# Zero rows behind each expert's region, written during attention instead of at the start of the expert stage

## The chip, the cores and the metric

The kernel runs on one core of one Trainium2 chip. The metric is the device time in microseconds, the median of several runs. One more execution was recorded by the hardware profiler; the rows shown below are from it.

## The reference, cut to what matters

A stack of four residual steps over x of shape 16 x 256 x 256: cross attention to a context, then a block of causal attention with a mixture of experts, then a "depool" step, then a quantized matrix product. What concerns the change is the mixture of experts:

```python
gate_logits = nx @ gate_W
topk_vals, topk_idx = jax.lax.top_k(gate_logits, TOP_K)          # 2 of 8 experts for each token
...
for e in range(N_EXPERTS):
    h = jax.nn.gelu(jnp.einsum('bsd,fd->bsf', nx, fc1_w[e]) + fc1_b[e], approximate=False)
    y = jnp.einsum('bsf,df->bsd', h, fc2_w[e]) + fc2_b[e]
    moe_out = moe_out + y * dense_gates[..., e:e + 1]
```

There are 16 x 256 = 4096 tokens; each goes to 2 of 8 experts, so 8192 rows of 256 numbers go through an expert.

## The kernel before

The program has a set-up and three stages with a barrier of all engines between them: attention, experts, last stage. In each stage every engine runs its own list of instructions, and only semaphores (counters that a finished instruction or transfer raises) tie the lists together.

**Attention** works on one batch of 256 tokens at a time, in turns. In turn t three things are under way at once: cross attention of batch t (names with x), causal attention of batches t-1 and t-2 (names with c), and the routing of batch t-3. Turns 0 to 3 and 15 to 18 are written out, the turns between are one hardware loop. At the end of a batch's routing the GpSimd engine (POOL) scatters its normalized rows to a buffer `xs` in device memory, in `r_scatter` (L378): four indirect transfers of 128 rows each, to the places in `placeu` that VectorE (DVE) has worked out. `xs` has a region of 4352 rows for each expert, and rows fill a region from its start, so batch b writes nowhere behind row 256 (b+1) of any region.

SyncE (SP) issues the loads of attention: `load_ctx` for batch b brings `res` (the rows of x, 256 KB, L258), stores `uo` of the batch before (L262), and brings `ctxb` (the context, 512 KB, L263). `res` of batch b waits until DVE has taken the statistics of batch b-1 from its rows, the other two until the context of batch b-1 has been read. Before its loop SP also writes seven spare tiles of zeros from the SBUF tile `empty` (L277).

**The expert stage** takes the rows in 39 tiles of 256. A tile may reach behind the last row of a region, and those rows have to hold finite numbers, so the stage begins by writing 256 rows of zeros behind the end of each region (`pad`, L1235 and L1236): four transfers issued by SP and four by ScalarE (ACT), 256 KB each, from the tile `zeros`. Where a region ends is known only at run time, so DVE first writes the ends to `pad_u`, and SP and ACT read each from there. SP's list at the start of the stage: the first expert's weights in four parts of 512 KB into `wf`, `hf`, `hid_h` and `hid_l` (L1241), the bias `b1`, its four `pad` transfers, a wait for all eight (`s_padded`), a wait for DVE's table of tiles (`s_tab`), and then the tiles' rows into `xt` (L1250). TensorE (PE) turns a tile (L1410, into `pt`), DVE weighs it (`nf`, L1359), ACT and DVE split it in two bf16 parts (`nx_h`, `nx_l`), and the products begin (L1426). Meanwhile ACT and DVE split the first expert's weights in two bf16 parts, ACT the high ones (`w_h`, L1288), DVE the low ones (`w_l`, L1353); DVE does this behind the table and ahead of four small steps on `plug` (to L1382), and the weighing of the first tile stands behind those. POOL loads and splits the weights of experts 1 to 7 (L1270 to L1276).

Of the kernel before, what the change touches and what calls it, by code (L numbers as in the profile page):

```python
# [9 lines left out]
U32 = mybir.dt.uint32  # L10
# [4 lines left out]
P = 128  # L15
# [4 lines left out]
QT = S // P  # L20
# [82 lines left out]
def attention_phase(nc, io, keep, sem):  # L103
# [13 lines left out]
    with ExitStack() as ctx:  # L117
# [46 lines left out]
        ob = ctx.enter_context(nc.psum_tensor("ob", [P, 4, S], F32))  # L164

        s_load, s_ctx, s_set = sem("a_load"), sem("a_ctx"), sem("a_pool_setup")
        s_empty, s_x = sem("a_empty_rows"), sem("a_x")
        t_full, t_free = [sem(f"t_full{n}") for n in range(2)], [sem(f"t_free{n}") for n in range(2)]
        s1_full, s1_free = sem("s1_full"), sem("s1_free")
        s2_full = sem("s2_full")  # L170
# [82 lines left out]
        @block.sync  # L253
        def _(sp):
            def load_ctx(t, lag):
                passed(sp, XD0, "stats", t, lag, 1)

                sp.dma_start(res[:, TOK(t, lag), :], io["x"][bass.ds(t.b(lag), 1)].rearrange("o (t p) d -> p (o t) d", p=P)).then_inc(s_x, 16)  # L258
                passed(sp, XD0, "klo", t, lag, 1)
                passed(sp, XP1, "u", t, lag, 1)  # L260
                if t.ref - lag - 1 >= 0:
                    sp.dma_start(keep["u_d"][bass.ds(t.b(lag) - 1, 1)].rearrange("o (t p) d -> p (o t) d", p=P), uo[:]).then_inc(s_u, 16)  # L262
                sp.dma_start(ctxb[:], io["ctx"][bass.ds(t.b(lag), 1)].rearrange("o (t p) d -> p (o t) d", p=P)).then_inc(s_ctx, 16)  # L263

            load_ctx(Turn(0), 0)
            for dst, src in (
                (wqkv[:], io["wqkv"].rearrange("(k p) n -> p k n", p=P)),
                (wo[:], io["wo"].rearrange("(k p) n -> p k n", p=P)),
                (wgate[:], io["wgate"].rearrange("(k p) n -> p k n", p=P)),
            ):  # L270
                sp.dma_start(dst, src).then_inc(s_load, 16)
            load_ctx(Turn(1), 0)

            sp.wait_ge(s_set, 2)
            spare = NTILE - TOPK * B * S // SLOTS
            for n in range(spare):
                sp.dma_start(xs[E * REGION + n * SLOTS:E * REGION + (n + 1) * SLOTS, :].rearrange("(s p) d -> p s d", p=P),  # L277
                             empty[:].unsqueeze(1).broadcast_to((P, ST, D))).then_inc(s_empty, 16)
            with sp.Fori(2, B) as b:
                load_ctx(Turn(b, 2), 0)  # L280
            sp.wait_ge(XP1.sem, XP1.at("u", B - 1))
            sp.dma_start(keep["u_d"][B - 1:B].rearrange("o (t p) d -> p (o t) d", p=P), uo[:]).then_inc(s_u, 16)
            sp.wait_ge(s_empty, 16 * spare)
            sp.wait_ge(s_u, 16 * B)


        @block.gpsimd
        def _(pool):
# [83 lines left out]
            def r_scatter(t, lag):  # L372

                passed(pool, RD, "placeu", t, lag)
                for k in range(TOPK):
                    for tt in range(QT):
                        n = k * QT + tt
                        pool.indirect_dma_start(xs[:, :], bass.IndirectOffsetOnAxis(placeu[:, n:n + 1], 0), xh2[:, tt, :], None)\  # L378
                            .then_inc(s_rows, 16)
# [767 lines left out]
def expert_phase(nc, io, keep, sem):  # L1147
# [6 lines left out]
    NH = 4  # L1154
    CHUNK = F
    PARTS = (KD * F + FT * D) // CHUNK
    FILLED, TABLE = 1, 17
    PEEL, LAST = 3, 2
    with ExitStack() as ctx:
        def sb(name, shape, dt=F32):  # L1160
            return ctx.enter_context(nc.sbuf_tensor(name, shape, dt))
# [6 lines left out]
        fill, tiles_i, tiles, ends, starts = sb("region_fill", [P, E]), sb("tiles_i", [P, E], I32), sb("tiles", [P, E]), sb("tile_ends", [P, E]), sb("starts", [P, E + 1])  # L1168
        one8, shift = sb("one8", [P, E]), sb("shift", [P, E])
        ex, ex7, row = sb("ex", [1, NTILE]), sb("ex7", [1, NTILE], U32), sb("row", [1, NTILE])  # L1170
        row_u, pad_u = sb("row_u", [1, NTILE], U32), sb("pad_u", [1, E], U32)
        zeros = sb("zeros", [P, D])
        s_plug, s_plug_out = sem("plug_steps"), sem("plug_stored")
        xt = [sb(f"xt{n}", [P, ST, D]) for n in range(2)]
        nf = sb("nf", [P, KD, SLOTS])
# [8 lines left out]
        hb = [ctx.enter_context(nc.psum_tensor(f"hb{n}", [P, 512], F32)) for n in range(NH)]  # L1184
        yb = [ctx.enter_context(nc.psum_tensor(f"yb{n}", [P, 512], F32)) for n in range(ST)]

        s_b1, s_w, s_split, s_zero, s_padded = sem("b1_load"), sem("w_load"), sem("w_split"), sem("zeros_set"), sem("rows_padded")
        s_first, s_high0 = [sem(f"w_first{n}") for n in range(PARTS)], sem("w_first_high")
        s_eg, s_tab = sem("gate_exp"), sem("tile_table")
        s_xt, s_t, s_nf, s_nh, s_nl = [sem(f"x_tile{n}") for n in range(2)], sem("x_turned"), sem("x_weighed"), sem("x_high"), sem("x_low")  # L1190
# [36 lines left out]

        first = [wf[:], hf[:].rearrange("p k s -> p (k s)")] + [h[:].rearrange("p k s -> p (k s)").bitcast(F32) for h in hid]

        def pad(eng, experts):  # L1230

            eng.wait_ge(s_zero, 1)
            eng.wait_ge(s_tab, FILLED)
            for e in experts:
                r = eng.value_load(pad_u[0:1, e:e + 1], min_val=e * REGION, max_val=e * REGION + B * S)  # L1235
                eng.dma_start(rows_of(xs, r, SLOTS), zeros[:].unsqueeze(1).broadcast_to((P, ST, D))).then_inc(s_padded, 16)  # L1236

        @block.sync
        def _(sp):
            for n, (src, _) in enumerate(weight_parts(0)):  # L1240
                sp.dma_start(as_part(first[n], n), src).then_inc(s_first[n], 16)  # L1241
            sp.dma_start(b1[:], io["fc1b"]).then_inc(s_b1, 16)
            pad(sp, range(0, E // 2))
            sp.wait_ge(s_padded, 16 * E)
            sp.wait_ge(s_tab, TABLE)

            def load_x(j, n, h):
                r = sp.value_load(row_u[0:1, bass.ds(j, 1)], min_val=0, max_val=NROWS - SLOTS)
                wait(sp, s_t, j - 1)
                sp.dma_start(xt[n][:], rows_of(xs, r, SLOTS)).then_inc(s_xt[n], 16)  # L1250

            tiles_loop(sp, load_x)
            sp.wait_ge(s_plug, 4)
            sp.dma_start(keep["plug_d"][:, :], keep["plug"][0:B, :]).then_inc(s_plug_out, 16)
            sp.wait_ge(s_plug_out, 16)
            for n in range(2):
                sp.wait_ge(s_out[n], 16 * ((NTILE + 1 - n) // 2))

        @block.gpsimd
        def _(pool):  # L1260
            pool.memset(zeros[:], 0.0).then_inc(s_zero, 1)

            def split_weights(e):

                for n, (src, (high, low)) in enumerate(weight_parts(e)):
                    done = e * (2 * PARTS) + 2 * n
                    got = as_part(wf[:], n).unsqueeze(1)
                    pool.wait_ge(s_split, done)
                    pool.sem_inc(s_w_seen, 1)
                    pool.dma_start(as_part(wf[:], n), src).then_inc(s_w, 16)  # L1270
                    pool.wait_ge(s_w, (e - 1) * (16 * PARTS) + 16 * (n + 1))
                    pool.sem_inc(s_w_seen, 1)
                    pool.tensor_copy(high, got).then_inc(s_split, 1)
                    pool.wait_ge(s_split, done + 1)
                    pool.sem_inc(s_w_seen, 1)
                    pool.tensor_tensor(low, got, high, ALU.subtract).then_inc(s_split, 1)  # L1276

            split_weights(1)
            with pool.Fori(2, E) as e:
                split_weights(e)  # L1280

        @block.scalar
        def _(act):
            act.activation(eg[:], keep["gap"][:], ACT.Exp).then_inc(s_eg, 1)
            pad(act, range(E // 2, E))
            for n, (_, (high, _)) in enumerate(weight_parts(0)):
                act.wait_ge(s_first[n], 16)
                act.activation(high, as_part(first[n], n).unsqueeze(1), ACT.Copy).then_inc(s_high0, 1)  # L1288

            def x_high(j):  # L1290
                act.wait_ge(s_nf, j + 1)
                act.activation(nx[0][:], nf[:], ACT.Copy).then_inc(s_nh, 1)

            x_high(0)
            act.wait_ge(s_b1, 16)
            act.wait_ge(s_split, 2 * PARTS)
            act.wait_ge(s_tab, TABLE)

            def body(j, n, h):
                e = act.value_load(ex7[0:1, bass.ds(j, 1)], min_val=0, max_val=E - 1)  # L1300
                for f in range(FT):
                    act.wait_ge(s_h, j * FT + f + 1)
                    wait(act, s_lo, j * FT + f + 1 - NH)
                    act.activation(hf[:, f % NH, :], hb[f % NH][:, 0:SLOTS], ACT.Gelu, bias=b1[:, bass.ds(e * FT + f, 1)]).then_inc(s_gelu, 1)  # L1304
                if not isinstance(j, int) or j + 1 < NTILE:
                    x_high(j + 1)
                wait(act, s_out[n], h * 16)
                for k in range(ST):
                    act.wait_ge(s_y, j * ST + k + 1)
                    act.activation(yt[n][:, k, :], yb[k][:, 0:D], ACT.Copy).then_inc(s_yt, 1)  # L1310
                act.wait_ge(s_yt, j * ST + ST)
                act.dma_start(rows_of(ys, j * SLOTS, SLOTS), yt[n][:]).then_inc(s_out[n], 16)

            tiles_loop(act, body)

        @block.vector
        def _(v):
# [6 lines left out]
                v.wait_ge(s_tab, count[0])  # L1324


            after(v.tensor_copy(pad_u[:], base[0:1, :]))
            after(v.memset(one8[:], 1.0))
            after(v.tensor_tensor(fill[:], base[:], cf[:, CF_REG:CF_REG + E], ALU.subtract))
            after(v.tensor_scalar(tiles_i[:], fill[:], float(SLOTS - 1), None, ALU.add))  # L1330
# [485 lines left out]
```

## Time and profile before

| What | Value |
|---|---|
| Time, median of 3 runs | 1733.75 us (1731.26 to 1738.88) |
| Time of the profiled execution | 1729.99 us |
| Its span, first to last instruction | 1728.3 us |
| Mean granted TensorE clock in it | 0.898 |
| PE busy | 1431.3 us (83%) |
| DVE busy | 1112.0 us (64%) |
| ACT busy | 711.9 us (41%) |
| POOL busy | 542.6 us (31%) |

Attention fills the span up to about 1047 us, the experts up to about 1490 us, the last stage the rest. A busy share is an average over stages with different limits. A transfer has two times: its issue, which occupies the issuing engine's queue (SPq, ACTq, POOLq), and its landing, counted from the issue. A row of the timeline gives the start and the time it took in us, the engine, the line, the operation with out<-in, the count, and in brackets how long the engine had been idle and who released it.

### The profile page before, as it was taken

Reading aid. Unit: us, or ns where it says so; the run is one execution under the profiler, and the core shown is the slowest. Engines: PE = TensorE matmul, PEld = TensorE weight load, DVE = VectorE, ACT = ScalarE, POOL = GpSimd, SP = SyncE. Lnnn points to the kernel's source line nnn. Section 1 sums busy time; section 2 is a strip of 40 time slices with the busy share of each in tenths; the row PEclk is TensorE's granted clock in tenths of the full one; section 3 lists DMA queues with packets and bytes.
Section 4 is the critical chain, followed back from the end, with each engine's and each line's share of the span. In section 5 each row is a group of like instructions: output and inputs, shape, how many; then the busy total and the mean of one; then the engine's idle time right before and its main releaser. Section 6 shows DMA issues by size and latency. Waiting matters only on the chain. (4 is left out here: it accounts for less than half of the span.)

```text
span 1728.3 us, 40362 instructions
## 1 busy us (share of the span) xinstructions
PE 1431.3 (83%) x12368; PEld 928.8 (54%) x12385; DVE 1112.0 (64%) x2886; ACT 711.9 (41%) x1429; POOL 542.6 (31%) x653
## 2 busy tenths in 40 slices
PE   2788898888898888888888872999999999967775
PEld 1244444444444444444444432878888888855554
DVE  4576767767767767776666324666665555548887
ACT  1355445544454455454444222434344344412333
POOL 4221333322333233322331112454543000036662
PEclk9699889998989999999888755999999999978887
DMA  2200100100010001000000005333332111123332
GB/s 76 85 11 22 38 26 13 36 31 24 18 36 30 24 18 36 30 24 18 30 16 4 13 13 166 110 92 103 94 105 67 48 43 45 40 66 105 115 104 66
DMA packets 64492, 88.40 MB, mean 51 GB/s; under 512 B 7587, under 2 KB 52019, under 8 KB 64438
## 3 DMA queue, kind: packets, MB, share of 16 engines
q1 hardware_dynamic: 42566, 44.95, 8.5%
q0 software_dynamic: 10176, 31.47, 6.1%
q10 hardware_dynamic: 11696, 11.27, 1.9%
q8 instruction: 32, 0.52, 0.1%
q14 instruction: 22, 0.18, 0.0%
HBM read 56.70 MB, written 30.97 MB: 51 GB/s over the span
## 5 line engine op out<-in xcount | busy, mean ns | idle before, releaser
L443 ACT ACTIVATE prob<-s 128x512 f32<-128x512 f32 (+1 forms) x512 | 273.1, 543 | 342.8 <-PE s L864 201.2
L569 DVE TENSOR_REDUCE negm_x<-s 128x2 f32<-128x512 f32 x256 | 171.4, 684 | 95.2 <-PE s L834 94.0
L1369 DVE CAST hid_h<-hf 128x256 bf16<-128x256 f32 x312 | 99.1, 318 | 158.7 <-ACT hf L1304 156.5
L569 DVE TENSOR_REDUCE negm_c<-s 128x2 f32<-128x256 f32 (+1 forms) x256 | 137.8, 549 | 76.4 <-PE s L836 74.2
L1426 PE MATMUL hb<-nx_h,w_h 128*128 128x256 bf16 x624 | 171.4, 275 | 12.4 <-ACT hf L1304 9.3
L1304 ACT ACTIVATE hf<-hb,b 128x256 f32<-128x256 f32 x312 | 135.4, 474 | 101.3 <-PE hb L1426 81.8
L1441 PE MATMUL yb<-w_h,hid_h 128*128 x624 | 170.0, 272 | 5.6 <-DVE hid_l L1372 4.9
L1426 PE MATMUL hb<-nx_l,w_h 128*128 128x256 bf16 x624 | 171.1, 274 | 0.0
L1426 PE MATMUL hb<-nx_h,w_l 128*128 128x256 bf16 x624 | 171.0, 274 | 0.0
L1441 PE MATMUL yb<-w_h,hid_l 128*128 x624 | 170.1, 273 | 0.0
L1441 PE MATMUL yb<-w_l,hid_h 128*128 x624 | 170.0, 272 | 0.0
L1372 DVE TENSOR_TENSOR hid_l<-hf,hid_h 128x256 bf16<-128x256 f32 x312 | 134.8, 442 | 0.0
L834 PE MATMUL s<-kt_x,qt_x 52*128 52x256 bf16 x512 | 114.6, 315 | 16.0 <-DVE negm_x L569 12.1
L378 POOL DMA_INDIRECT xs<-xh,placeu x64 | 63.9, 999 | 173.6 <-DVE place L706 158.9
L905 PE MATMUL tb<-wqkv,nxt 128*128 128x512 f32 (+1 forms) x256 | 112.2, 565 | 0.6 <-ACT nxt L465 0.4
L864 PE MATMUL s<-qt_c,kt_c 64*128 64x128 bf16 x768 | 100.6, 248 | 8.5 <-DVE qt_c L561 8.4
L860 PE MATMUL s<-qt_x,kt_x 64*128 64x256 bf16 x512 | 99.2, 279 | 8.9 <-DVE qt_x L561 5.9
L825 PE MATMUL s<-cb 128*128 128x256 bf16 x256 | 73.0, 285 | 18.7 <-DVE negm_c L569 15.0
L836 PE MATMUL s<-kt_c,qt_c 52*128 52x128 bf16 x768 | 88.2, 223 | 0.0
L879 PE MATMUL ob<-prob,v_x 128*32 128x256 f32 x1024 | 83.4, 398 | 2.4 <-ACT prob L443 2.3
L843 PE MATMUL s<-cb 128*128 128x256 bf16 x256 | 82.0, 320 | 3.4 <-ACT prob L443 2.2
L879 PE MATMUL ob<-prob,v_c 128*32 128x256 f32 (+1 forms) x1024 | 83.2, 405 | 0.0
(291 smaller groups left out, 3003.5 us busy)
## 6 DMA issues: line engine op xcount, KB each, us to landing
wf<-in_fc POOLq DMA_DIRECT2D x28, 512.0 KB, 4.2
xt<-xs SPq DMA_DIRECT2D x39, 256.0 KB, 2.7
ys<-yt ACTq DMA_DIRECT2D x39, 256.0 KB, 2.1
ctxb<-in_ctx SPq DMA_DIRECT2D x16, 512.0 KB, 3.7
res<-in_x SPq DMA_DIRECT2D x16, 256.0 KB, 2.7
u_d<-uo SPq DMA_DIRECT2D x16, 256.0 KB, 2.3
u<-u_d SPq DMA_DIRECT2D x16, 256.0 KB, 2.8
out<-out_t SPq DMA_DIRECT2D x16, 256.0 KB, 2.5
```

Source lines behind the costliest of these rows:

```text
L443: act.activation(prob[:, n % NPT, :, lo:S], s2[n % 2][:, :, lo:S], ACT.Exp).then_inc(p_full, 1)
L569: v.tensor_reduce(negm[k][:, qq, h0:h0 + 3:2], s1[n % 2][:, :, 0:keys], AX.X, ALU.max, negate=True).then_inc(s1_free, 1)
L834: last = pe.matmul(out[:, j, :], q, kt[k][r0:r0 + 52, h // 2, :], start=True, stop=True)
L860: last = pe.matmul(out[:, j, :], key, qt[k][r0:r0 + HB, h // 2, :], start=True, stop=True)
L864: last = pe.matmul(out[:, j, qs_], key, qt[k][r0:r0 + HB, h // 2, qs_], start=False, stop=j == 1 and qq == QT - 1)
L879: last = pe.matmul(ob[32 * col:32 * col + 32, quad, lo:S], v1[k][:, kk, 4 * quad + col, :], prob[:, (2 * m + col % 2) % NPT, col // 2, lo: ...
L905: pe.matmul(out, lhs[:, k, tt * P:(tt + 1) * P], w[:, k, lo:lo + n], start=k == 0, stop=False)
L1304: act.activation(hf[:, f % NH, :], hb[f % NH][:, 0:SLOTS], ACT.Gelu, bias=b1[:, bass.ds(e * FT + f, 1)]).then_inc(s_gelu, 1)
L1369: v.tensor_copy(hid[0][:, f, :], hf[:, f % NH, :]).then_inc(s_hi, 1)
L1372: v.tensor_tensor(hid[1][:, f - 1, :], hf[:, (f - 1) % NH, :], hid[0][:, f - 1, :], ALU.subtract).then_inc(s_lo, 1)
L1426: last = pe.matmul(hb[f % NH][:, 0:SLOTS], w1[wp][:, one, k, f * P:(f + 1) * P].rearrange("p o f -> p (o f)"), nx[xp][:, k, :], start=i == ...
L1441: last = pe.matmul(out, hid[hp][:, f, k * P:(k + 1) * P], w2[wp][:, one, f, :].rearrange("p o d -> p (o d)"), start=False, stop=f == FT - ...
```

## The change

The eight `pad` transfers go, and with them `zeros`, `pad_u`, and the waits on them. Instead SP writes zeros over all of every region during attention: `clean(i)` writes rows 256 i to 256 i + 255 of each of the 8 regions, 8 transfers of 256 KB, from the tile `empty`. It is called for i = 0 and 1 ahead of SP's loop, for i = b behind `load_ctx` of batch b in the loop, and for i = 16 behind the loop: 17 times 8 = 136 transfers. Each call first waits until the call before it has landed. A scatter of batch b waits until the calls up to i = b have landed.

```diff
+            regions = xs[0:E * REGION, :].rearrange("(e r) d -> e r d", e=E)
+            def clean(i, before):
+                wait(sp, s_clean, before)
+                for e in range(E):
+                    sp.dma_start(regions[e, bass.ds(i * S, S), :].rearrange("(s p) d -> p s d", p=P),
+                                 empty[:].unsqueeze(1).broadcast_to((P, QT, D))).then_inc(s_clean, 16)
+            clean(0, 0)
+            clean(1, 16 * E)
             with sp.Fori(2, B) as b:
                 load_ctx(Turn(b, 2), 0)
+                clean(b, b * (16 * E))
+            clean(B, B * (16 * E))
...
             sp.wait_ge(s_empty, 16 * spare)
+            sp.wait_ge(s_clean, (B + 1) * (16 * E))
...
             def r_scatter(t, lag):
                 passed(pool, RD, "placeu", t, lag)
+                pool.wait_ge(s_clean, (t.b(lag) + 1) * (16 * E))
+                pool.sem_inc(s_seen[pool.engine], 1)
...
-        def pad(eng, experts):
-            eng.wait_ge(s_zero, 1)
-            eng.wait_ge(s_tab, FILLED)
-            for e in experts:
-                r = eng.value_load(pad_u[0:1, e:e + 1], min_val=e * REGION, max_val=e * REGION + B * S)
-                eng.dma_start(rows_of(xs, r, SLOTS), zeros[:].unsqueeze(1).broadcast_to((P, ST, D))).then_inc(s_padded, 16)
...
             sp.dma_start(b1[:], io["fc1b"]).then_inc(s_b1, 16)
-            pad(sp, range(0, E // 2))
-            sp.wait_ge(s_padded, 16 * E)
             sp.wait_ge(s_tab, TABLE)
...
-            pool.memset(zeros[:], 0.0).then_inc(s_zero, 1)
...
             act.activation(eg[:], keep["gap"][:], ACT.Exp).then_inc(s_eg, 1)
-            pad(act, range(E // 2, E))
...
-            after(v.tensor_copy(pad_u[:], base[0:1, :]))
```

SP's loop of attention before the change: the loads of one batch, then back (ISA and REGISTER_ALU rows work out waits and addresses; what a row waits for stands in brackets).

```order
L258 ISA [waits x_dve_pre]
L258 DMA res<-in_x 128x2x256
L202 REGISTER_ALU
L202 ISA [waits x_dve_pre]
L262 ISA [waits x_pool]
L262 DMA u_d<-uo 128x2x256
L263 ISA
L263 DMA ctxb<-in_ctx 128x2x512
L279 REGISTER_ALU
L279 COMPARE_AND_BRANCH
L282 DMA u_d<-uo 128x2x256 [waits x_pool]
```

The same place after it, from the store of `uo` to what stands behind the loop; the pair of L285 rows stands eight times in the loop.

```order
L262 DMA u_d<-uo 128x2x256
L263 ISA
L263 DMA ctxb<-in_ctx 128x2x512
L197 REGISTER_ALU
L285 ISA [waits a_clean_rows]
L285 DMA xs<-empty 128x2x256
...
L290 REGISTER_ALU
L290 COMPARE_AND_BRANCH
L285 DMA xs<-empty 128x2x256 [waits a_clean_rows]
L285 DMA xs<-empty 128x2x256 x7
L295 DMA u_d<-uo 128x2x256 [waits x_pool]
```

Eight transfers stand between the load of one batch's context and the wait for the next batch's rows, and eight more behind the loop.

SP at the start of the expert stage before the change, from the last part of the weights to the first tile (the four rows of `pad_u` and `zeros` stand four times):

```order
L1241 DMA hid_l<-in_fc 128x4x256
L1242 DMA b<-in_fc1b 128x64
L1235 TENSOR_LOAD pad_u [waits tile_table,zeros_set]
L1235 ISA x2
L1236 ISA
L1236 DMA xs<-zeros 128x2x256
...
L1248 TENSOR_LOAD row_u [waits tile_table,rows_padded]
L1248 ISA x2
L1250 ISA
L1250 DMA xt<-xs 128x2x256
```

And after it:

```order
L1248 DMA hid_l<-in_fc 128x4x256
L1249 DMA b<-in_fc1b 128x64
L1253 TENSOR_LOAD row_u [waits tile_table]
L1253 ISA x2
L1255 ISA
L1255 DMA xt<-xs 128x2x256
```

The first tile's rows now stand directly behind the bias, and wait for the table alone.

## Rows read from the trace of the kernel before

**Rows 1.** The page: the span, and the DMA engines' busy tenths in 40 slices.

```profile
span 1728.3 us, 40362 instructions
DMA  2200100100010001000000005333332111123332
```

**Rows 2.** Stretches: busy and count by engine, clock, DMA share, GB/s.

```profile
1047.00:1066.00 19.00, 0.13 (x1) 0.16 (x2) 10.61 (x25) 4.34 (x5) 2.24 (x4) 0.50 0.84 278
```

**Rows 3.** Waits of PE from 1066 to 1500: total, times, longest.

```profile
PE pt L1410 <- DMA xt<-xs: 30.4, 1, 30.4
```

**Rows 4.** Timeline of SP's and ACT's queues from 1047 to 1066.

```profile
1047.35 0.36 SPq L1241 DMA_DIRECT2D wf<-in_fc  x1
1047.76 0.43 SPq L1241 DMA_DIRECT2D hf<-in_fc  x1
1048.67 3.87 ACTq L1236 DMA_DIRECT2D xs<-zeros  x4
1050.98 4.50 SPq L1236 DMA_DIRECT2D xs<-zeros  x4
1062.44 1.57 SPq L1250 DMA_DIRECT2D xt<-xs  x2
```

**Rows 5.** Waits of SP's queue: total, times, longest.

```profile
SPq L1248 <- DMA xs<-zeros: 6.1, 1, 6.1
```

**Rows 6.** DMA issues: count, size, median us from issue to landing.

```profile
xs<-empty SPq DMA_DIRECT2D x7, 256.0 KB, 4.1
xs<-xh,placeu POOLq DMA_INDIRECT x64, 2.4
xs<-zeros SPq DMA_DIRECT2D x4, 256.0 KB, 7.2
wf<-in_fc SPq DMA_DIRECT2D x1, 512.0 KB, 3.8
hf<-in_fc SPq DMA_DIRECT2D x1, 512.0 KB, 4.7
hid_l<-in_fc SPq DMA_DIRECT2D x1, 512.0 KB, 8.8
```

**Rows 7.** Timeline of DVE, ACT and PE from 1052 to 1070.

```profile
1052.32 0.17 DVE L1348 TENSOR_SCALAR ex<-ex 1x39 uint32<-1x39 f32 x1
1057.57 1.06 ACT L1288 ACTIVATE w_h<-hid_l 128x1024 bf16<-128x1024 f32 x1 [1.86 <-DMA hid_l<-in_fc]
1061.09 0.28 DVE L1382 TENSOR_SCALAR plug<-nf 16x256 f32<-16x256 f32 x1
1065.87 1.08 PE L1410 MATMUL pt<-cf,xt 128*128 128x128 f32 x4 [30.43 <-DMA xt<-xs]
1067.07 0.99 DVE L1359 TENSOR_SCALAR nf<-pt,lncol 128x256 f32<-128x256 f32 x2 [5.70 <-PE pt L1410]
1069.60 0.39 PE L1426 MATMUL hb<-nx_h,w_h 128*128 128x256 bf16 x1 [2.64 <-DVE nx_l L1362]
```

**Rows 8.** Timeline of SP's queue in attention: ahead of the loop, and one turn.

```profile
53.57 0.41 SPq L258 DMA_DIRECT2D res<-in_x  x1
99.63 0.40 SPq L258 DMA_DIRECT2D res<-in_x  x1
...
598.70 0.39 SPq L263 DMA_DIRECT2D ctxb<-in_ctx  x1
622.58 0.38 SPq L258 DMA_DIRECT2D res<-in_x  x1
```

**Rows 9.** Timeline of POOL, PE and DVE in the same turn, around a scatter.

```profile
607.02 1.11 POOL L378 DMA_INDIRECT xs<-xh,placeu  x1 [9.06 <-DVE place L706]
612.67 1.14 POOL L317 COPY ks_c<-ks_c 128x512 bf16<-128x512 bf16 x1 [0.74 <-ACT ks_c L418]
616.10 1.07 PE L791 MATMUL tb<-cb,ks_c 128*128 128x128 bf16 x16 [0.89 <-DVE v_c L623]
637.74 1.07 DVE L650 TENSOR_SCALAR xh<-xp,mv,rs 128x256 f32<-128x256 f32 x2
```

More of the change, by code:

```diff
@@ L166, in attention_phase @@
         s_load, s_ctx, s_set = sem("a_load"), sem("a_ctx"), sem("a_pool_setup")
-        s_empty, s_x = sem("a_empty_rows"), sem("a_x")
+        s_empty, s_x, s_clean = sem("a_empty_rows"), sem("a_x"), sem("a_clean_rows")
         t_full, t_free = [sem(f"t_full{n}") for n in range(2)], [sem(f"t_free{n}") for n in range(2)]
@@ L1156, in expert_phase @@
     PARTS = (KD * F + FT * D) // CHUNK
-    FILLED, TABLE = 1, 17
+    TABLE = 16
     PEEL, LAST = 3, 2
@@ L1170, in expert_phase @@
         ex, ex7, row = sb("ex", [1, NTILE]), sb("ex7", [1, NTILE], U32), sb("row", [1, NTILE])
-        row_u, pad_u = sb("row_u", [1, NTILE], U32), sb("pad_u", [1, E], U32)
-        zeros = sb("zeros", [P, D])
+        row_u = sb("row_u", [1, NTILE], U32)
         s_plug, s_plug_out = sem("plug_steps"), sem("plug_stored")
@@ L1185, in expert_phase @@
         yb = [ctx.enter_context(nc.psum_tensor(f"yb{n}", [P, 512], F32)) for n in range(ST)]
-        s_b1, s_w, s_split, s_zero, s_padded = sem("b1_load"), sem("w_load"), sem("w_split"), sem("zeros_set"), sem("rows_padded")
+        s_b1, s_w, s_split = sem("b1_load"), sem("w_load"), sem("w_split")
         s_first, s_high0 = [sem(f"w_first{n}") for n in range(PARTS)], sem("w_first_high")
```

## The prediction

> **What bounds the kernel now.** I begin with the page. The span is 1728.3 us, and the DMA row shows the engines that move data at 0 to 2 tenths through the whole of attention, but at 5 in the slice in which the expert stage begins [rows 1]. So the change takes transfers out of a crowded place and puts many more into a nearly empty one. Next come the stretches: from 1047 to 1066 the DMA engines are 84% busy and move 278 GB/s, while PE works 0.13 us [rows 2]. The table of waits says why: the longest single wait of PE in the expert stage is 30.4 us for the first tile's rows `xt` [rows 3]; part of that lies ahead of the barrier at 1047.3. The timeline of SP shows where SP is meanwhile: four weight parts from 1047.35, four `pad` transfers from 1050.98 that are issued by 1055.48, then nothing until `xt` at 1062.44 [rows 4]. SP waited 6.1 us of that for zeros to land [rows 5]. So at this one place the zeros end last, ahead of SP, PE, and then everything else: PE's turning of the tile at 1065.87, DVE's weighing at 1067.07, the first product at 1069.60 [rows 7].
>
> **The change part by part: the start of the expert stage.** The wait for the zeros goes, and what is late next has to be found. There are two candidates, and the later one decides when DVE weighs the first tile (1067.07 now).
>
> First the tile's rows. SP now waits only for the table, whose last step ends at 1052.32 + 0.17 = 1052.49 [rows 7]; with the cast to `pad_u` gone (one step like this one and its gap, about 0.3 us) at 1052.2. From the end of the wait to the issue SP took 1062.44 - 1055.48 - 6.1 = 0.86 us [rows 4, 5], so `xt` is issued at about 1053.0, 9.4 us earlier. From issue to PE's first transpose it took 1065.87 - 1062.44 = 3.43 us, and to the end of the four 4.5 us [rows 4, 7]: 1057.5, somewhat later if the rows queue behind weights that are still moving. This 9.4 us is the upper bound of the gain.
>
> Then DVE's own list. The weighing stands behind the low half of the last weight part and the `plug` steps. Now ACT begins on the last part at 1057.57, when it has landed, and DVE's `plug` steps end at 1061.09 + 0.28 = 1061.37, 3.80 us later [rows 7]; this chain does not change. DVE then waited 5.70 us for PE. If the last part lands when it does now, DVE is free at 1061.4 and the gain is 1067.07 - 1061.4 = 5.7 us. That is the lower bound, without any relief for the weights.
>
> Is there relief? The first part lands 3.8 us after 1047.35, at 1051.15; the second 4.7 us after 1047.76, at 1052.46: 1.3 us for 512 KB. The last lands 8.8 us after its issue (1057.5, where ACT begins), so the third and fourth take 5.0 us together, 2.5 us each [rows 4, 6, 7]. The slow-down sets in where the zeros of ACT (from 1048.67) and SP (from 1050.98) are in flight. Were the last two parts to take 1.3 us each, the last would land at 1055.1, 2.4 us earlier, and DVE would weigh at 1059.0. This row is nearest to what the stage will look like without zeros, so I take it, less 0.1 to 0.2 us for the tile's rows and the bias in the same queue: a gain of 8.0 us. PE's four transposes end 1.5 us ahead of that, so DVE's list is the next thing that is late.
>
> The Trainium skill, "DMA: Bandwidth & Descriptors", section "Issuing engines are not separate DMA queues", states that transfers from SP, ACT and GpSimd all run on the same 16 DMA engines and interleave. By that rule ACT's zeros do delay SP's weights, and the gain is the one with relief, 8.0 us; by the landing of the last part as it stands in the row, it is 5.7 us.
>
> Behind the first weighing nothing is added or taken away, and PE then runs without a long wait to the end of the stage (the wait of [rows 3] is the one long wait there, and none for a later expert's weights stands in that list), so an earlier start is an earlier end. POOL begins its weights when DVE has split the first ones, about 2.4 us earlier with relief.
>
> **The change part by part: attention.** Added are 136 transfers of 256 KB, 35.7 MB. Their cost on SP: the nearest rows are 0.38 us for an issue by itself and 4.50 / 4 = 1.13 us with address work in between [rows 4, 8]; eight take 3.0 to 9.0 us. In the loop they stand between the context's load (598.70) and the next rows' load (622.58), in 23.5 us in which SP waits [rows 8], so nothing behind them on SP comes later. The context's load itself is ahead of them in the queue. In the wait ahead of each call the eight transfers before have long landed (a turn is some 58 us). Ahead of the loop stand 16: the third batch's rows, now issued at 53.57, come later by 16 issues (6 to 18 us) and one landing of a full call (4.1 to 7.2 us [rows 6]), at worst at 79, and land behind 2.1 MB, 7.5 us at 278 GB/s, at about 90; the load issued at 99.63, which waits for their reader, shows that they are read only shortly before 99 [rows 8]. Cost: nothing, cover 9 us at worst.
>
> On the DMA engines a call moves 2.1 MB, 7.5 us at 278 GB/s [rows 2], of a turn of 58 us that leaves them nearly idle [rows 1]. From 599.1 it lasts to 607 or, with the landing of 4.1 us behind the last slow issue, to 612. What else is in flight then is the scatter, whose first transfer starts at 607.02 [rows 9]. It lands 2.4 us after issue now; at worst 7.2 us, as the zeros beside weights did [rows 6]. Its reader is DVE's next write of `xh2` at 637.74 [rows 9], 20 us later. Cost: nothing.
>
> On POOL each scatter gets one more wait, already met, and a semaphore step, some tenths of a microsecond by the gap of 0.74 us that now holds such steps [rows 9]. POOL's next work, the copy of `ks_c` at 612.67, had been idle 0.74 us for ACT, and PE reads that copy at 616.10, 2.3 us after its end at 613.81: 3.0 us of cover. Without cover it would be 0.2 us in 16 turns, 3 us. The last scatter ahead of the barrier has no cover: 0.1 us.
>
> **The sum.** 0.1 lost, 8.0 gained: the profiled execution of 1729.99 us would come to 1722.1. The median of the runs, 1733.75, is 3.8 us above it; from there 1725.8.
>
> **The rivals.** (1) No relief: the weights land as late as now, DVE's `plug` steps end at 1061.4, gain 5.7 us, 1728.1. For it: the four weight parts alone are 2.1 MB, which at the 278 GB/s of the stretch take 7.5 us. Against it: the first two came 1.3 us apart.
> (2) Slower: the zeros hold POOL. If an indirect transfer can't be issued while a call of zeros fills the DMA engines, the first scatter waits until 612 instead of 607.02; 5.2 us less the cover of 3.0 leaves 2.2 us in each of the 12 turns in which a scatter follows a call, 26 us, against 8 gained: 1752. It decides from 3.7 us of holding on, (8.0 / 12) beyond the cover. Against it: the scatter's four issues now take the same time in every turn, and POOL's queue is not SP's.
> (3) No change: the zeros slow PE's or DVE's own work while they move. A loss of 0.5 us in each of 16 turns eats the 8 us: 1734. Against it: ACT's 1.06 us for 1024 columns at 1057.57 stood in the crowded stretch [rows 7]; no row tells of PE there.
>
> **How the numbers follow.** Forecast (7 to 9.4 us gained) 0.66, no relief 0.17, POOL held 0.09, engines slowed 0.08. The likeliest gives 1725.8. Below, the gain is bounded by 9.4 us off the lowest run, 1731.26, so 1722, and I go 2 us below that for three runs' spread being larger than shown; above, the third rival and the runs' own spread lead to 1737. Left out above is the second. About 0.5% (8.7 us) is what a measurement of this kernel tells from no change, and my sum lies just under it. Of the forecast about half would be measured over that bound, of the first rival a tenth: faster 0.36, slower 0.09, same 0.55.
>
> **What would show it.** The first `xt` issue near 1053.0; the last weight part split by ACT near 1055.1; DVE's weighing right behind `plug`, near 1059, no longer waiting for PE; PE's wait for the first tile some 8 us shorter. In attention the barrier stays at 1047 within 2 us, SP's rows of L258 and L263 keep their times, and POOL's copy of `ks_c` still waits for ACT. I am wrong if the barrier moves, if `ks_c` waits behind the scatter, or if the weights land at 1057.

## The result, and the profile after

The changed kernel takes 1726.33 us (median of 9 runs, 1715.93 to 1732.37) against 1736.42 us (1729.24 to 1739.65) of the kernel before in runs beside it: ratio 0.9937, 95% interval 0.9913 to 0.9961, so 10.9 us faster by the ratio, between 6.8 and 15.1 (the two medians differ by 10.1). Its profiled execution took 1720.37 us, with a span of 1718.7 us.

The page of it, the rows that answer to [rows 1]: in attention the DMA engines are now busy for 2 tenths or more in 14 of the 24 slices.

```profile
span 1718.7 us, 40726 instructions
DMA  2602220221122022202300003333333111123332
```

The start of the expert stage in the timeline of the changed kernel; lines are those of the changed kernel (L1248 was L1241, L1255 was L1250, L1290 was L1288, L1411 was L1410, L1383 was L1382, L1360 was L1359, L1427 was L1426).

```profile
1048.45 0.36 SPq L1248 DMA_DIRECT2D wf<-in_fc  x1
1054.26 4.84 SPq L1255 DMA_DIRECT2D xt<-xs  x3
1056.49 1.06 ACT L1290 ACTIVATE w_h<-hid_l 128x1024 bf16<-128x1024 f32 x1 [0.47 <-DMA hid_l<-in_fc]
1057.46 1.09 PE L1411 MATMUL pt<-cf,xt 128*128 128x128 f32 x4 [21.49 <-DMA xt<-xs]
1060.02 0.28 DVE L1383 TENSOR_SCALAR plug<-nf 16x256 f32<-16x256 f32 x1
1060.33 0.99 DVE L1360 TENSOR_SCALAR nf<-pt,lncol 128x256 f32<-128x256 f32 x2
1062.86 0.39 PE L1427 MATMUL hb<-nx_h,w_h 128*128 128x256 bf16 x1 [4.31 <-DVE nx_l L1363]
```

Count from the barrier, the issue of `wf`, since the barrier itself stands elsewhere in each execution. The tile's rows are issued 5.81 us behind it (15.09 before, [rows 4]); ACT splits the last weight part at 8.04 (10.22 before); DVE's weighing is at 11.88 (19.72 before) and the first product at 14.41 (22.25 before, [rows 7]). That is 7.84 us. The weighing now has no wait for PE in its brackets: it stands 0.03 us behind the end of the last `plug` step, 1060.30, while PE's transposes were over at 1058.55.

The landings, from the list of DMA issues (count, size, median us from issue to landing):

```profile
xs<-empty SPq DMA_DIRECT2D x143, 256.0 KB, 4.0
hid_l<-in_fc SPq DMA_DIRECT2D x1, 512.0 KB, 6.7
```

The last weight part lands 6.7 us after its issue instead of 8.8 [rows 6]. One turn of attention on SP's queue, to set beside [rows 8]:

```profile
601.72 0.40 SPq L263 DMA_DIRECT2D ctxb<-in_ctx  x1
602.42 6.04 SPq L285 DMA_DIRECT2D xs<-empty  x8
628.01 0.39 SPq L258 DMA_DIRECT2D res<-in_x  x1
```

The eight issues take 6.04 us of the 25.9 us in which SP had nothing to do. POOL in the same turn, beside [rows 9]:

```profile
612.65 1.11 POOL L394 DMA_INDIRECT xs<-xh,placeu  x1 [11.65 <-DMA xs<-empty]
618.10 1.14 POOL L331 COPY ks_c<-ks_c 128x512 bf16<-128x512 bf16 x1 [0.54 <-ACT ks_c L434]
```

The second row is what the prediction asked for: the copy of `ks_c` still waits for ACT, with 0.54 us of idle time where it had 0.74. The first is a trap of the view. Its brackets say that the scatter waited for zeros; summed up the view of waits says so for 10 of 16 scatters:

```profile
POOL xs L394 <- DMA xs<-empty: 98.5, 10, 11.6
POOL xs L394 <- DVE place L722: 66.3, 6, 16.6
```

Before the change the 16 scatters waited 158.9 us for `place`; now the two rows give 164.8. Of two waits the view names the semaphore that moved last, and the counter of the zeros moves again in every turn, for a later batch. DVE's `placeu` of this turn ended at 611.63: it was the places that POOL waited for. Only 5.9 us in 16 turns are new. From the end of `place` to the scatter it is about 0.94 instead of 0.76 us in the turns of the loop, and 0.78 instead of 0.22 in the last four. That these are the extra wait and the semaphore step themselves, and not zeros, is shown by the run further down that writes all zeros ahead of the loop: there every zero had landed long before the first scatter, the distances are the same, and the view names `place` for all 16:

```profile
POOL xs L393 <- DVE place L721: 163.8, 16, 16.6
```

They cost something in one place. The last scatter stands ahead of the barrier with nothing to cover it. First the kernel before, then the changed one:

```profile
1036.54 0.16 DVE L706 TENSOR_SCALAR place<-placef 128x4 f32<-128x4 f32 x1
1036.92 1.06 POOL L378 DMA_INDIRECT xs<-xh,placeu  x1 [8.56 <-DVE place L706]
```

```profile
1037.08 0.16 DVE L722 TENSOR_SCALAR place<-placef 128x4 f32<-128x4 f32 x1
1038.02 1.06 POOL L394 DMA_INDIRECT xs<-xh,placeu  x1 [9.12 <-DVE place L722]
```

From the end of `place` to the scatter it was 0.22 us and is now 0.78. The barrier stands 1.10 us later, 0.56 of it from here and 0.54 from attention ahead of `place`. Only the 0.56, a distance between two neighbouring rows, can be laid to the change: in the nine profiles of this text that keep the loads of attention in their places the barrier stands anywhere from 1041.51 to 1056.61 us.

### The profile page after: what moved, and what is told of

Read it like the earlier page. It is cut to its first block and busy times, and to the rows that moved or that the text cites. A ratio compares the mean times of both kernels' runs of the same rounds, so it can differ in the third digit from the quotient of the medians.

```text
span 1718.7 us, 40726 instructions
## 1 busy us (share of the span) xinstructions
PE 1431.1 (83%) x12384; PEld 927.6 (54%) x12385; DVE 1112.9 (65%) x2885; ACT 712.3 (41%) x1429; POOL 546.2 (32%) x652
## 5 line engine op out<-in xcount | busy, mean ns | idle before, releaser
L1370 DVE CAST hid_h<-hf 128x256 bf16<-128x256 f32 x312 | 107.6, 346 | 153.6 <-ACT hf L1306 151.3
L1427 PE MATMUL hb<-nx_h,w_h 128*128 128x256 bf16 x624 | 171.4, 275 | 10.8 <-ACT hf L1306 6.5
L1427 PE MATMUL hb<-nx_l,w_h 128*128 128x256 bf16 x624 | 171.1, 274 | 0.0
L1427 PE MATMUL hb<-nx_h,w_l 128*128 128x256 bf16 x624 | 171.1, 274 | 0.0
L1373 DVE TENSOR_TENSOR hid_l<-hf,hid_h 128x256 bf16<-128x256 f32 x312 | 126.9, 417 | 0.0
L394 POOL DMA_INDIRECT xs<-xh,placeu x64 | 64.2, 1003 | 179.4 <-DMA xs<-empty 98.5
L1276 POOL CAST w_h<-wf 128x1024 f32 (+1 forms) x28 | 51.2, 1828 | 108.5 <-DMA wf<-in_fc 108.5
```

What stands on the lines that cost most here:

```text
L1370: v.tensor_copy(hid[0][:, f, :], hf[:, f % NH, :]).then_inc(s_hi, 1)
L1373: v.tensor_tensor(hid[1][:, f - 1, :], hf[:, (f - 1) % NH, :], hid[0][:, f - 1, :], ALU.subtract).then_inc(s_lo, 1)
L1427: last = pe.matmul(hb[f % NH][:, 0:SLOTS], w1[wp][:, one, k, f * P:(f + 1) * P].rearrange("p o f -> p (o f)"), nx[xp][:, k, :], start=i == ...
```

## The experiments

Two theories stood against each other. A: all of the gain is the earlier start of the expert stage, and the zeros in attention are free. B: attention pays for the zeros, and the start of the expert stage brings more than the profile says. Two more questions came up: how the 7.84 us divide between the wait and the traffic, and what is late next. A kernel without any zeros was not tried, since the rows behind a region must hold finite numbers.

**Zeros doubled in attention.**

```diff
                     sp.dma_start(regions[e, bass.ds(i * S, S), :]...).then_inc(s_clean, 16)
+                wait(sp, s_dump, before)
+                for e in range(E):
+                    sp.dma_start(keep["dump"][e * S:(e + 1) * S, :]...).then_inc(s_dump, 16)
```

> Every call of clean writes its eight transfers of zeros and then eight more of the same size to a buffer of its own that nobody reads; the result is unchanged. Theory A (the zeros cost attention nothing, all of the gain is the earlier start of the expert stage): the barrier behind attention, at 1047.35 us before and 1048.45 us after the change, stays within 2 us of those, and the ratio to the kernel before is that of the changed kernel, 0.994 (0.991 to 0.996). Theory B (the zeros cost attention something that the start of the expert stage pays for, 0.5 us a turn or 8 us in all): the barrier moves to some 1056 us and the ratio is 0.998 or more. SP's issues for one turn grow from 6 us to about 12 us, inside the 25 us that it waits anyway.

Measured: 1722.47 us (7 runs), ratio 0.9908 (0.9874 to 0.9942). So twice the zeros are no slower. SP's issues took 12.2 us in a turn. But the one profiled execution, the slowest of the seven, had its barrier where theory B had put it:

```profile
1056.61 0.35 SPq L1253 DMA_DIRECT2D wf<-in_fc  x1
```

Timed runs and one profile disagreed, so the same kernel was profiled again.

> The kernel with doubled zeros once more, for a second profiled execution: in the first one the barrier behind attention stood at 1056.6 us, though the timed runs were no slower than those of the changed kernel. If that was the clock of that execution and not the zeros, the barrier stands between 1043 and 1058 us with laps of the loop between 56.5 and 60.4 us as in every other profile, and the mean lap differs from the first look; if it is the zeros, the barrier stands at 1056 us again and most laps take 60 us again.

```profile
1049.86 0.35 SPq L1253 DMA_DIRECT2D wf<-in_fc  x1
```

This time it stood at 1049.86, and the execution took 1724.47 us. The laps of attention explain the first. The table gives the time in us from one issue of `ctxb` to the next on SP's queue, from the third lap on:

| Kernel | Laps |
|---|---|
| before | 60.7 57.6 57.9 59.6 59.2 60.3 56.7 57.9 57.9 59.6 59.2 |
| changed | 58.3 59.5 61.2 57.5 59.2 60.5 59.2 60.3 56.7 57.9 57.9 |
| zeros doubled | 59.2 59.2 60.3 59.2 60.3 59.2 60.3 59.2 58.6 59.6 59.2 |
| zeros doubled, again | 59.3 61.1 59.1 60.4 59.2 60.3 56.7 57.9 57.9 59.6 59.2 |

The same lengths return in the same order with and without zeros: 56.7, 57.9, 57.9, 59.6, 59.2, 60.3. In the first profile of the doubled zeros the laps ran between 59.2 and 60.3 for eight turns in a row. The laps of the table add up to 3.6 us more in it than in the second, the two laps ahead of them to 3.1 us more: that is the barrier's 6.75 us. Theory B is refuted by the timed runs, and the barrier of a single profile tells nothing about 8 us. So one sign of the prediction, that the barrier stays at 1047 within 2 us, could not decide: a profile can miss that mark though the zeros cost nothing.

**One half of the change alone: zeros in attention, and the expert stage as before.**

```diff
+            clean(0, 0) ... clean(B, B * (16 * E))      # as in the changed kernel
             pad(sp, range(0, E // 2))                    # kept
             sp.wait_ge(s_padded, 16 * E)                 # kept
```

> The zeros in attention as in the changed kernel, and the expert stage as it was before, with its eight transfers of zeros and the wait for them. So one half of the change alone. Theory A: from the barrier to the first weighing 19.7 us as before (11.9 in the changed kernel), a barrier 0.5 to 1 us later than before, ratio 1.000 to 1.001. Theory B (attention loses 8 us to the zeros): ratio 1.004. A third theory, that the zeros in attention gain something by themselves: ratio below 0.998.

Measured: 1735.35 us (12 runs), ratio 0.9999 (0.9972 to 1.0025).

```profile
1043.96 0.36 SPq L1257 DMA_DIRECT2D wf<-in_fc  x1
1066.47 0.39 PE L1442 MATMUL hb<-nx_h,w_h 128*128 128x256 bf16 x1 [2.64 <-DVE nx_l L1378]
```

The first product stands 22.51 us behind the barrier, 22.25 before the change. So the zeros in attention cost nothing that can be measured (at most 0.25% or 4 us by the interval) and gain nothing that can be (at most 0.28%); what the change gains, it gains behind the barrier.

**The traffic back, issued by POOL, and nobody waits.**

```diff
+            pool.memset(zeros[:], 0.0).then_inc(s_zero, 1)
+            pool.wait_ge(s_zero, 1)
+            for e in range(E):
+                pool.dma_start(keep["dump"][e * SLOTS:(e + 1) * SLOTS, :]..., zeros[:]...).then_inc(s_dumped, 16)
...
+            sp.wait_ge(s_dumped, 16 * E)      # at the end of SP's list
```

> The changed kernel, and at the start of the expert stage POOL issues eight transfers of zeros of 256 KB to a buffer that nobody reads; nobody waits for them until the end of the stage. So the traffic is back and the wait is not. Theory A (5.7 us of the gain are the wait, about 2 us are weights that land earlier without the zeros): the last weight part lands 8 to 9 us after its issue (6.7 in the changed kernel, 8.8 before), the first weighing stands 13.5 to 14.2 us behind the barrier instead of 11.9, and the ratio is 0.995. Rival (the relief of the weights has another cause than the zeros): last part at 6.7 us, weighing at 11.9 us, ratio 0.994.

Measured: 1727.9 us (10 runs), ratio 0.9967 (0.9936 to 0.9998).

```profile
1046.16 0.36 SPq L1249 DMA_DIRECT2D wf<-in_fc  x1
1046.76 5.78 POOL L1271 DMA_DIRECT2D dump<-zeros  x8 [0.30 <-POOL zeros L1268]
1052.25 11.18 SPq L1256 DMA_DIRECT2D xt<-xs  x3
1061.80 1.09 PE L1419 MATMUL pt<-cf,xt 128*128 128x128 f32 x4 [28.11 <-DMA xt<-xs]
1064.68 0.99 DVE L1368 TENSOR_SCALAR nf<-pt,lncol 128x256 f32<-128x256 f32 x2
```

```profile
hid_l<-in_fc SPq DMA_DIRECT2D x1, 512.0 KB, 13.3
```

The direction was right, the size far off: the last part lands after 13.3 us instead of the 8 to 9 expected, and the weighing stands at 18.52 us, nearly where it was before. POOL sends its eight within 6.4 us of the barrier, beside all four weight parts; before the change ACT's four began at 1.3 us and SP's stood behind the weights. The tile's rows are late too, 9.55 us from issue to PE where the changed kernel has 3.20, though no zeros stand in SP's own queue. The traffic alone, placed early, can cost nearly as much as wait and traffic together. That asked for a version with the zeros at their old places.

**The traffic at its old places, without the wait.**

```diff
-                eng.dma_start(rows_of(xs, r, SLOTS), zeros[:]...).then_inc(s_padded, 16)
+                eng.dma_start(rows_of(keep["dump"], e * SLOTS, SLOTS), zeros[:]...).then_inc(s_padded, 16)
...
             pad(sp, range(0, E // 2))
-            sp.wait_ge(s_padded, 16 * E)
...
+            sp.wait_ge(s_padded, 16 * E)      # at the end of SP's list
```

> Zeros in attention as in the changed kernel, and the expert stage as before the change with its eight transfers issued at the same places of SP's and ACT's lists, but to a buffer that nobody reads; the wait for them stands at the end of SP's list. So the traffic and the issues of before, without the wait. Theory A1 (the wait is worth 5.7 us by itself, as the sum had it): the first tile's rows are issued 9 us behind the barrier instead of 15, the last weight part lands 8.8 us after its issue, first weighing 14.0 us and first product 16.6 us behind the barrier (22.3 before, 14.4 in the changed kernel). Rival A2 (what counts is the traffic: SP's own zeros stand ahead of the tile's rows in its queue, so these land behind them whether SP waits or not): the rows are issued at 9 us but land at 14.5 us or later, the first weighing comes at 16 to 17 us, the first product at 18.5 to 20 us.

Measured: 1723.8 us (10 runs), ratio 0.9946 (0.9923 to 0.9969).

```profile
1044.03 0.36 SPq L1257 DMA_DIRECT2D wf<-in_fc  x1
1052.35 18.85 SPq L1265 DMA_DIRECT2D xt<-xs  x4
1059.42 1.09 PE L1426 MATMUL pt<-cf,xt 128*128 128x128 f32 x4 [27.85 <-DMA xt<-xs]
1063.27 0.39 PE L1442 MATMUL hb<-nx_h,w_h 128*128 128x256 bf16 x1 [2.76 <-DVE nx_l L1378]
```

The times of the rival A2 held. The rows are issued at 8.32 us, but PE can begin only 7.07 us after that (3.43 us before the change), and the first product stands at 19.24 us. Taking the wait away alone brings 3.0 us there. A2 lays the lateness to SP's zeros alone, which stand ahead of the rows in its queue; how much of it is theirs is seen when they go, in the next run. By time this kernel gains 9.4 us (5.4 to 13.4), more than that: its profile has 2.8 us less behind the first product as well, see the sum further down, and the rest is open.

**ACT's four transfers alone.** As the kernel without the wait, and SP's `pad` gone too.

```diff
-            pad(sp, range(0, E // 2))
```

> As the kernel without the wait, and SP's four transfers of zeros gone too: only ACT's four are left, at the place they had before the change, to a buffer that nobody reads. Theory A (the zeros are what delays the weights, in proportion): the last weight part lands 7.5 to 8.3 us after its issue, between 6.7 (no zeros) and 8.8 (eight), the first product 15 to 16.3 us behind the barrier. Rival (half the zeros do nothing, or all of the damage): 6.7 us and 14.4 us, or 8.8 us and 16.6 us.

Measured: 1717.71 us (one run).

```profile
1041.51 0.36 SPq L1257 DMA_DIRECT2D wf<-in_fc  x1
1047.84 18.99 SPq L1264 DMA_DIRECT2D xt<-xs  x4
1054.23 1.09 PE L1425 MATMUL pt<-cf,xt 128*128 128x128 f32 x4 [25.18 <-DMA xt<-xs]
1058.19 0.39 PE L1441 MATMUL hb<-nx_h,w_h 128*128 128x256 bf16 x1 [2.87 <-DVE nx_l L1377]
```

```profile
hid_l<-in_fc SPq DMA_DIRECT2D x1, 512.0 KB, 8.9
```

Theory A's proportion fell: with four transfers the last weight part lands after 8.9 us, with all eight at their old places after 8.8 (before), 9.1 and 9.2 (the half of the change and the kernel without the wait), and with none after 6.7 to 6.9. The first product stands at 16.68. So ACT's four, issued beside the weights from another queue, do nearly all of the damage to them; SP's four, behind the weights in the same queue, add 0.3 us at most.

The tile's rows are delayed by both. PE begins on them 9.01 us behind the barrier in the changed kernel, at 12.72 with ACT's zeros alone (6.39 us after the issue, although SP's queue holds no zeros), and at 15.39 with all eight and no wait. So A2's mechanism is right but not the whole: SP's four cost the rows 2.67 us and ACT's four, from the other queue, 3.71. With ACT's alone PE has turned the tile at 13.81 us and DVE weighs it at 14.16, right behind `plug`: of what ACT's zeros delay, the weights end last.

Taken away in this order, the 7.84 us divide as follows, first product behind the barrier; another order could share them otherwise. Profiles of one expert stage differ by some 0.2 to 0.3 us in this time: 14.41 to 14.62 in four of the changed one, 22.25 and 22.51 in two of the one before.

| Kernel | us | what it has less than the one above |
|---|---|---|
| before | 22.25 | |
| zeros at their old places, no wait | 19.24 | the wait: 3.01 |
| ACT's zeros alone | 16.68 | SP's four transfers: 2.56 |
| changed | 14.41 | ACT's four transfers: 2.27 |

**All zeros ahead of the loop.**

```diff
             clean(0, 0)
-            clean(1, 16 * E)
+            for i in range(1, B + 1):
+                clean(i, i * (16 * E))
             with sp.Fori(2, B) as b:
                 load_ctx(Turn(b, 2), 0)
-                clean(b, b * (16 * E))
-            clean(B, B * (16 * E))
```

> The changed kernel with all 17 calls of clean ahead of SP's loop instead of one in each turn. The same 136 transfers, the same result. Theory A (the zeros are free only because each turn's eight fit in the time that SP waits and are landed before anything else is needed): a call takes about 10 us (6 us of issues and 4 us of landing), so the rows of the third batch are issued at about 215 us instead of 64 and their reader, at about 99 us now, waits some 118 us: 1840 us. Rival (the place does not matter, the engines that move data have room): 1722 us.

Measured: 1809.7 us (one run).

```profile
48.57 130.20 SPq L285 DMA_DIRECT2D xs<-empty  x136
179.20 0.42 SPq L258 DMA_DIRECT2D res<-in_x  x1
183.47 0.40 SPq L258 DMA_DIRECT2D res<-in_x  x1
```

The place matters, as theory A had it, by 83 us instead of 118. A call takes 130.20 / 17 = 7.66 us, not the 10 expected: issues and landings overlap, and 2.1 MB in 7.66 us are 274 GB/s, the rate of [rows 2]. The third batch's rows come at 179.20; their reader, which the last row follows, is late by 183.5 - 100.0 = 83.5 us.

**Weighing first, and POOL's wait off the path.**

```diff
+                pool.wait_ge(s_clean, (t.b(lag) + 1) * (16 * E))
+                pool.sem_inc(s_seen[pool.engine], 1)
                 passed(pool, RD, "placeu", t, lag)
-                pool.wait_ge(s_clean, (t.b(lag) + 1) * (16 * E))
-                pool.sem_inc(s_seen[pool.engine], 1)
...
+            weigh(0)
             ... # the four plug steps, in a buffer of their own
-            weigh(0)
             tiles_loop(v, body)
```

> The changed kernel with two orders altered, result unchanged: DVE weighs the first tile directly behind the low half of the last weight part and does its four plug steps (with a buffer of their own) behind that, and POOL takes its wait for the zeros ahead of its wait for the places instead of behind it. If DVE's own list is what is late next, the first weighing comes 1.4 us earlier, 10.4 us behind the barrier, limited then by PE's transposes, and the first product 13.0 us behind it instead of 14.4. If POOL's extra steps stand on the path of the last scatter, its first transfer starts 0.2 us behind the last place as before the change, not 0.8, and the barrier comes 0.5 us earlier. Together 2 us: ratio 0.9925. Rival (something else holds the weighing or the scatter): both times as in the changed kernel, ratio 0.9937.

Measured: 1720.32 us (7 runs), ratio 0.9904 (0.9869 to 0.9938).

```profile
1033.38 0.16 DVE L722 TENSOR_SCALAR place<-placef 128x4 f32<-128x4 f32 x1
1033.76 1.06 POOL L394 DMA_INDIRECT xs<-xh,placeu  x1 [8.56 <-DVE place L722]
1044.17 0.36 SPq L1249 DMA_DIRECT2D wf<-in_fc  x1
1046.75 0.51 SPq L1249 DMA_DIRECT2D hid_l<-in_fc  x1
1055.08 0.99 DVE L1361 TENSOR_SCALAR nf<-pt,lncol 128x256 f32<-128x256 f32 x2
1057.60 0.39 PE L1428 MATMUL hb<-nx_h,w_h 128*128 128x256 bf16 x1 [2.85 <-DVE nx_l L1364]
```

The scatter follows `place` by 0.22 us again, so POOL's two steps were the 0.56 us. The weighing stands at 10.91 us (11.88 in the changed kernel, 10.4 expected) and the first product at 13.43: 0.98 us earlier, not 1.4, because in this execution SP issued the last weight part 2.58 us behind the barrier instead of 1.36. Together 1.5 us by the profile. Its interval and that of the changed kernel (0.9913 to 0.9961) overlap, and the doubled zeros have nearly the same ratio: that it beats the changed kernel is shown by the rows of its profile, not by its time.

## Why the prediction was right, and where not

**The start of the expert stage.** Forecast 8.0 us, measured 7.84 from the barrier to the first weighing. Step by step: the tile's rows 9.4 us earlier, measured 9.28; the last weight part 2.4 us earlier, measured 2.18; DVE's own list late next, with PE's transposes 1.5 us ahead of it, measured 1.75. The rule that I drew on from the Trainium skill, "DMA: Bandwidth & Descriptors", section "Issuing engines are not separate DMA queues", is borne out: ACT's four transfers move the landing of a part that SP issued from 6.7 to 8.9 us, and PE's start on the tile's rows behind it from 3.20 to 6.39 us after their issue.

What missed here is the meaning of the lower bound. I called 5.7 us the gain "without any relief for the weights". The run with ACT's zeros alone gives 22.25 - 16.68 = 5.57 us, so the number stands, but only if SP's own zeros go. The wait by itself was worth 3.0 us: with all eight transfers left the first product stood at 19.24 us, since then the tile's rows, and not DVE's list, are late last. My sentence that the rows land "somewhat later if the rows queue behind weights that are still moving" has only the weights in it; zeros, from whichever queue, delay the rows as well.

**Attention.** Forecast: SP's eight issues fit into its wait, measured 6.04 us; the third batch's rows come later ahead of the loop with their reader still at 99, measured 64.37 instead of 53.57, and the next issue at 99.98 instead of 99.63; POOL's cover shrinks by some tenths, measured 0.74 to 0.54. The half with the zeros alone has ratio 0.9999, so the sum of these is nothing.

**The terms that were mis-sized.** The last scatter was forecast at 0.1 us and measured at 0.56, settled by the run in which the steps stand elsewhere. The stage behind the first weighing was put at nothing, and that step failed: it became shorter, by some 1.1 us for certain and by 2.80 us in this pair of profiles.

**The sum.** 0.1 lost and 8.0 gained were to bring the profiled execution to 1722.1; it came to 1720.37. The parts seen in the profile make 7.84 - 1.10 = 6.74 us up to the first product. The other 2.9 us of the span's 9.6 lie between the first product and the first load of the last stage, which marks the end of the expert stage (the 1490 us given ahead are too early: PE's last product of the experts ends at 1528.7):

```profile
1531.77 0.40 SPq L1508 DMA_DIRECT2D win<-in_win  x1
```

```profile
1522.23 0.39 SPq L1509 DMA_DIRECT2D win<-in_win  x1
```

From the first product that is 462.17 us before and 459.37 after. Among the waits of PE in the expert stage one has become shorter, first before and then after:

```profile
PE hb L1426 <- ACT hf L1304: 9.3, 15, 0.9
```

```profile
PE hb L1427 <- ACT hf L1306: 6.5, 16, 0.6
```

ACT makes `hf` from PE's products, and PE needs it before it can go on with its next ones. In every second tile ACT pauses longer ahead of the first `hf`, and late in the stage this pause is 2.14 us before and 1.96 after:

```profile
1463.31 2.70 ACT L1304 ACTIVATE hf<-hb,b 128x256 f32<-128x256 f32 x6 [2.14 <-PE hb L1426]
```

```profile
1453.93 2.70 ACT L1306 ACTIVATE hf<-hb,b 128x256 f32<-128x256 f32 x6 [1.96 <-PE hb L1427]
```

This is no accident of one execution. The pause is 2.14 us in both profiles with the expert stage of before (PE's waits for `hf` add up to 9.3 and 8.8 us), 1.94 to 1.96 in all six in which ACT issues no zeros (5.8 to 6.6 us), and 1.90 to 1.91 in the two in which ACT issues them to a buffer that nobody reads (5.5 and 5.4 us). So it goes with the kernel and not with the execution. The lists of ACT ahead of the tiles differ in the same way, and the change took four transfers out of that list; whether that is the cause, and how, no run shows.

About 1.1 us of the 2.80 is certain: from the turning of the 25th tile to the load of `win` it is 180.5 us in both profiles with the stage of before and 179.3 to 179.4 in the eight others. Ahead of that tile the stage moves by several microseconds between executions (279.96 to 283.32 us in the eight, 281.68 and 284.55 in the two), and PE's waits for DVE's `hid_l` went the other way, from 4.9 to 6.3 us; the other 1.7 us can't be told from that. I had written that behind the first weighing "nothing is added or taken away"; that the missing term was a gain is luck.

The steps 7.84 and 0.56 make 7.3 us (ratio 0.9958), with 1.1 us 8.4 and with all of the 2.80 10.1 (0.9942); measured are 10.9 by the ratio and 10.1 by the medians. All of these sums lie inside the interval, so the times do not tell them apart. The forecast time of 1725.8 lies only 0.5 us below the measured 1726.33, and that is luck too: the gain is larger than the 8.0 forecast, but the kernel before came out 2.7 us slower than in the three runs from which I had counted (1736.42 against 1733.75).

**The chances.** My sum lay 0.7 us under the bound of 0.5%, so I gave no measurable change 0.55 and faster 0.36. The measured time is 0.63% lower, with an interval from 0.39% to 0.87% that has the bound inside: the runs do not place it clearly on either side.

**The rivals.** No relief: refuted, 6.7 us against 8.8. POOL held by the zeros: refuted, its issues take 0.96 to 1.23 us with gaps of 0.30 us in both kernels, and `ks_c` waits for ACT. Engines slowed by the zeros: refuted by the half of the change (the rival's 8 us would be a ratio of 1.0046, outside its interval), by the doubled zeros, and by laps that return to the tenth.

## What to carry to other kernels

Work that a stage waits for at its beginning, and that depends on nothing but a place known beforehand, can be done earlier even if that takes 17 times the bytes, as long as it stands in a queue behind the loads that somebody waits for and is over before the next ones; the same bytes all at once cost 83 us here. A wait that is taken away gives back only what its traffic lets through: read, besides the wait, what stands ahead of the awaited transfer in its own queue and what runs beside it in others. When a list of instructions is changed ahead of a loop, look at the pauses inside the loop again: here one of them moved by 0.18 us in every second tile. And when a single profile and the timed runs disagree, profile the same kernel again before explaining the difference.

## What the runs showed of the hardware that I had not expected

- The laps of attention repeat a fixed sequence, 56.7, 57.9, 57.9, 59.6, 59.2, 60.3 us, in kernels with and without zeros, and an execution may stay on 59.2 and 60.3 for many turns. The mean granted clock over 100 to 800 us was lowest in the profile that did so, 0.91 in the first of the doubled zeros against 0.92 in the second and 0.93 in the kernel before, with PE busy for 607.50 us against 600.44 for nearly the same work. Whether the clock makes the laps or the laps the clock no run shows. The two rows are those of the kernel before and of the first profile of the doubled zeros:

```profile
100.00:800.00 700.00, 600.44 (x5819) 313.14 (x5831) 493.94 (x1215) 346.19 (x671) 212.00 (x294) 0.93 0.08 27
```

```profile
100.00:800.00 700.00, 607.50 (x5773) 312.82 (x5773) 490.51 (x1205) 343.88 (x667) 211.75 (x293) 0.91 0.29 99
```

- Of eight transfers of zeros, the four on ACT's queue did nearly all the damage to the weights on SP's (landing after 8.9 us with four, 8.8 to 9.2 with eight, 6.7 to 6.9 with none). The rows behind the weights were delayed by both: PE could begin on them at 9.01 us without zeros, 12.72 with ACT's four, 15.39 with all eight and no wait for them.
- One more wait that is already met, with a semaphore step behind it, put 0.56 us between a POOL instruction and the event that it really waits for in the last four turns, and 0.18 us in the turns of the loop.
